# The four order tables of a recurrent stage written anew

## The chip, the cores and the metric

One core of one Trainium2 chip runs the whole program. The metric is the time of one execution on the device, in microseconds (us), as the median of several runs. The engines are named as the profile names them: PE is TensorE (PEld its weight loads), DVE is VectorE, ACT is ScalarE, POOL is GpSimd, SP is SyncE.

## The reference

The program is one transformer block: a layer norm with modulation, an attention in which three small weight matrices per head are trained while the sequence is read, a projection, and a mixture of 64 experts with a shared one. The change lies in the middle part, the recurrence. One step of it, for a chunk of 64 tokens:

```python
gate = ki @ w0_
hb = ki @ w2_
sg = silu(gate)
hidden = sg * hb
dhidden = vi @ w1_.transpose(0, 2, 1)
dhbm = dhidden * sg
dgate = dhidden * hb
dgba = silu_backprop(dgate, gate)
w1g = newtonschulz5(jnp.einsum('bch,bcd->bhd', hidden * lr1i, vi))
w0g = newtonschulz5(jnp.einsum('bcd,bch->bdh', ki * lr0i, dgba))
w2g = newtonschulz5(jnp.einsum('bcd,bch->bdh', ki * lr2i, dhbm))
w1_ = w1_ + w1g
...
w1_ = w1_ / (jnp.linalg.norm(w1_, axis=1, keepdims=True) + 1e-05) * w1n
...
oi = silu(qi @ w0_) * (qi @ w2_) @ w1_
```

`newtonschulz5` divides a 128 x 128 gradient by its norm and twice takes `A = X @ X.T`, `Bm = b*A + c*(A @ A)`, `X = a*X + Bm @ X`, in bf16. Behind the recurrence each token's output is normalised, projected, gated, added to the input and normalised again; logits of the 64 experts follow, the best six are picked, and the token's row is written to the buffers of these experts.

## The kernel before

The recurrent stage is `phase_fast_weights`. It has two tiles, x = 0 and x = 1, that are in flight together. In each of 16 iterations a tile is one chunk of 64 tokens for two sequences and two heads, so four matrices (Q) for each of the three weights, which are called lots: W0, W2, W1. While one tile makes its gradients, the other goes through its Newton-Schulz steps, and then they change parts. So an iteration has two halves.

The stages of one tile, by their names in the code: `gate`, `hidden_base` and `hidden_back` are the products of the tokens with the weights; `both`, `token_dg`, `token_dhb` and `token_hid` on DVE make the token factors; `grads_0` to `grads_3` (line 792) make the gradients in PSUM. ACT copies them to X, DVE squares them, PE turns them (`turn`, L828), `row_sums` and `totals` add up the norms, `root` on POOL (L1364) takes the power, and `norms` on DVE (L1169 to 1173) the reciprocals. Then come `gram` (X X^T, L848), `a` (DVE, L1179), `poly` (L853, 854, 856), `b` (DVE, L1183), `x2` and `x2t` (L873, L866), and the second step, whose copies are ACT's (all on line 979): `gram2` (L879), `a2`, `poly2`, `b2`, `last` (L890). `update` (DVE, L1188) adds to the weight, `square` (ACT, L1011), `row_norms` (DVE, L1192), `row_root` (POOL, L1369), `factors` and `renorm` (DVE, L1205; POOL, L1374) scale its rows, and `back` (L901) turns it.

The side work of a tile that was finished an iteration or more ago runs between these: `read` (L910) and `output` (L920) are the products that read the weights, `turn_o` (L929), `project` (L939), `turn_x` (L947), and `logits` (L964, 966, 967) are PE's, `o_scale` (L1044), `o_square`, `o_keep`, `h_keep` and `l_keep` ACT's, `gate_x`, `norm_x` (L1232, 1234), `rows_x`, `pick` and `place` DVE's, `root_o`, `root_x` and `send` (L1359) POOL's. A send is one indirect DMA of 128 rows into the experts' buffers; in a half there are six of them, as one (part 0), four in a row (part 1) and one (part 2).

Products of a lot write a PSUM bank of their own, `prod`. What has none (`turn`, `x2`, the `back` of W1 and all the side work) shares two banks, `spare` 0 and 1, in the order of PE's table: `spare_bank` (L754) makes PE wait until the one that used the bank before it has been copied out.

What sets the order is four tables, `PE_ORDER`, `ACT_ORDER`, `DVE_ORDER` and `POOL_ORDER`. An entry is a stage's name, its tile, a lag in iterations, a lot, and for spare users the bank. `in_order` (L661) walks an engine's table 22 times and calls each entry for iteration `it - lag` if that is in range:

```python
for it in range(ITS + 6):
    for name, x, lag, *lot in order:
        if 0 <= it - lag < ITS + SIDE_LATE.get(name, 0):
            stages[name](x, it - lag, *lot)
```

Each engine executes its list strictly in that order, and waits on semaphores that the other engines raise.

Of the kernel before, what the change touches and what calls it, by code (L numbers as in the profile page):

```python
# [463 lines left out]


PE_ORDER = (
    ("gate", 0, 0), ("logits", 0, 3, 1), ("poly", 1, 1, 0), ("poly", 1, 1, 1), ("poly", 1, 1, 2), ("x2", 1, 1, 0, 1),
# [11 lines left out]
    ("last", 0, 0, 0), ("grads_0", 1, 0), ("project", 1, 2, 0), ("back", 1, 1, 2, 1), ("grads_1", 1, 0),  # L479
    ("last", 0, 0, 1), ("grads_2", 1, 0), ("turn", 1, 0, 0, 1), ("grads_3", 1, 0), ("turn", 1, 0, 1, 0),  # L480
    ("last", 0, 0, 2), ("gram", 1, 0, 0), ("turn", 1, 0, 2, 1), ("row_sums", 1, 0), ("gram", 1, 0, 1),
    ("turn_x", 0, 2, 1), ("totals", 1, 0), ("read", 1, 1, 0), ("back", 0, 0, 0), ("gram", 1, 0, 2), ("back", 0, 0, 1),
# [16 lines left out]
DVE_ORDER = (
    ("renorm", 0, 1, 1), ("norm_x", 1, 3), ("norms", 1, 1), ("a", 1, 1, 0), ("a", 1, 1, 1), ("a", 1, 1, 2),  # L500
    ("b", 1, 1, 0), ("b", 1, 1, 1), ("row_norms", 0, 1, 2), ("b", 1, 1, 2), ("read", 1, 2, 0), ("place", 1, 4),
    ("factors", 0, 1, 2), ("gate", 0, 0), ("slope", 0, 0), ("slope_2", 0, 0), ("both", 0, 0), ("token_dg", 0, 0),
    ("rows_x", 1, 3), ("token_dhb", 0, 0), ("update", 1, 1, 0), ("token_hid", 0, 0), ("row_norms", 1, 1, 0), ("update", 1, 1, 1), ("squares", 0, 0, 0), ("gate_x", 0, 2, 0), ("squares", 0, 0, 1),
    ("factors", 1, 1, 0), ("squares", 0, 0, 2), ("row_norms", 1, 1, 1), ("row_sums", 0, 0), ("renorm", 1, 1, 0),
    ("totals", 0, 0), ("update", 1, 1, 2), ("pick", 0, 3), ("factors", 1, 1, 1), ("renorm", 1, 1, 1),
    ("norm_x", 0, 2), ("norms", 0, 0), ("a", 0, 0, 0), ("a", 0, 0, 1), ("a", 0, 0, 2), ("b", 0, 0, 0),
    ("b", 0, 0, 1), ("row_norms", 1, 1, 2), ("b", 0, 0, 2), ("read", 0, 1, 0), ("place", 0, 3), ("factors", 1, 1, 2),
    ("gate", 1, 0), ("slope", 1, 0), ("slope_2", 1, 0), ("both", 1, 0), ("token_dg", 1, 0), ("rows_x", 0, 2),
    ("token_dhb", 1, 0), ("update", 0, 0, 0), ("token_hid", 1, 0), ("row_norms", 0, 0, 0),
    ("update", 0, 0, 1), ("squares", 1, 0, 0), ("gate_x", 1, 2, 0), ("squares", 1, 0, 1), ("factors", 0, 0, 0),  # L510
    ("squares", 1, 0, 2), ("row_norms", 0, 0, 1), ("row_sums", 1, 0), ("renorm", 0, 0, 0), ("totals", 1, 0),
    ("update", 0, 0, 2), ("pick", 1, 3), ("factors", 0, 0, 1),
)
# [1613 lines left out]
```

## Time and profile before

| what | value |
|---|---|
| time, median of 3 runs | 1797.34 us (1796.62 to 1799.48) |
| the profiled execution, its own time | 1798.54 us |
| its span in the profile | 1796.4 us |
| mean granted clock of PE, share of full speed | 0.957 |
| busy, share of the span: PE, DVE, ACT, POOL | 89%, 64%, 49%, 46% |
| the recurrent stage, first to last root on POOL | 161.8 to 890.6 us |

A row of the timeline gives the start, the duration, the engine, the line, the operation with output and input tile, the form and the count of like instructions taken together; in brackets, how long the engine stood idle before it and what ended that. "issue" is a release that the profile does not show, "remote" a semaphore whose setter it does not find. Busy PE is no measure of PE at its peak, since products overlap: the next begins before the one before has ended.

### The profile page before, as it was taken

How to read it: one execution, taken by the hardware profiler on the slowest of the kernel's cores; microseconds unless marked ns; L12 is line 12 of the kernel's file. 1: busy time of each engine (PE TensorE's matmuls, PEld its weight loads, DVE VectorE, ACT ScalarE, POOL GpSimd, SP SyncE). 2: the span in 40 equal slices, each digit the busy share in tenths (PEclk: the TensorE clock that was granted, in tenths of full speed). 3: DMA queues.
4: the chain of work that ended last, by engine and by line, in shares of the span. 5: the costliest groups of instructions: out<-in, count | busy, mean ns of one | idle time of the engine just before them, and what ended most of it. 6: DMA issues, size and time to landing. Idle time of an engine off the chain costs nothing. (4 is left out here: it accounts for less than half of the span.)

```text
span 1796.4 us, 40820 instructions
## 1 busy us (share of the span) xinstructions
PE 1597.5 (89%) x11171; PEld 1192.5 (66%) x11235; DVE 1147.8 (64%) x4093; ACT 882.8 (49%) x2156; POOL 820.1 (46%) x882
## 2 busy tenths in 40 slices
PE   7995889888888888889852999999999999998996
PEld 4664677666666666667641777777777777776764
DVE  5664788877877788888864554444444444433876
ACT  4773666666666666666641333333333333332221
POOL 2332434656566566666675233333333333332333
PEclk9996999999999999999975999999999999999999
DMA  3864444444444532232224555555555556324997
GB/s 133 257 222 142 130 142 126 151 152 137 131 151 144 160 94 82 82 90 87 67 100 149 150 163 163 165 163 161 156 164 164 153 164 194 90 56 100 268 275 184
DMA packets 260030, 263.25 MB, mean 147 GB/s; under 512 B 83564, under 2 KB 231386, under 8 KB 259825
## 3 DMA queue, kind: packets, MB, share of 16 engines
q1 hardware_dynamic: 196016, 170.45, 32.8%
q0 software_dynamic: 21504, 51.18, 8.1%
q10 hardware_dynamic: 42304, 39.08, 8.1%
q8 instruction: 105, 1.72, 0.4%
q14 instruction: 101, 0.82, 0.2%
HBM read 141.78 MB, written 127.18 MB: 150 GB/s over the span
## 5 line engine op out<-in xcount | busy, mean ns | idle before, releaser
L1700 POOL DMA_INDIRECT scratch_y<-e_eo,e_goes x256 | 252.0, 985 | 408.4 <-ACT e_eo L1790 337.0
L1726 PE MATMUL e_psGU<-wgu,e_xT 128*128 x1024 | 352.9, 467 | 4.2 <-ACT e_xT L1783 2.6
L1834 DVE COPY e_hT<-e_psH 88x256 f32<-88x256 f32 x256 | 107.7, 421 | 338.9 <-PE e_psH L1735 269.6
L1742 PE MATMUL e_psD<-wd,e_hT 88*128 x1024 | 263.6, 379 | 0.0
L1726 PEld LDWEIGHTS e_psGU<-wgu,e_xT 128*128 128x128 f32 x1024 | 186.6, 190 | 89.9 <-issue 21.5
L1369 POOL TENSOR_TENSOR f_wnr<-f_wss,f_half 128x4 f32<-128x4 f32 x96 | 110.2, 1148 | 243.9 <-DVE f_wss L1192 243.3
L1359 POOL DMA_INDIRECT scratch_buf<-rows,dest x180 | 186.4, 1035 | 44.0 <-issue 44.0
L1779 ACT ACTIVATE e_sgm<-e_psGU 128x176 f32<-128x176 f32 x256 | 81.3, 318 | 237.4 <-PE e_psGU L1726 205.9
L1742 PEld LDWEIGHTS e_psD<-wd,e_hT 88*128 88x128 f32 x1024 | 173.8, 190 | 14.3 <-issue 0.3
L1790 ACT ACTIVATE e_eo<-e_psD 128x256 f32<-128x256 f32 x256 | 98.4, 384 | 162.5 <-issue 97.9
L1712 PEld LDWEIGHTS e_psX<-ident,e_xg 128*128 128x128 f32 x512 | 72.4, 142 | 78.4 <-issue 40.2
L1712 PE MATMUL e_psX<-ident,e_xg 128*128 128x128 f32 x512 | 98.5, 274 | 10.7 <-DMA e_xg<-scratch_buf 10.7
L1783 ACT ACTIVATE e_xT<-e_psX 128x256 f32<-128x256 f32 x256 | 97.2, 380 | 6.0 <-issue 5.7
L1011 ACT ACTIVATE f_wsq<-f_WT 128x512 f32<-128x512 f32 x96 | 60.7, 632 | 68.7 <-DVE f_WT L1188 63.5
L856 PEld LDWEIGHTS prod<-f_A 128*128 128x128 bf16 x768 | 59.8, 99 | 46.6 <-issue 2.2
L284 PE MATMUL q_psQ<-q_wq,q_hT 128*128 128x512 f32 (+1 forms) x256 | 90.1, 496 | 0.0
L979 ACT ACTIVATE f_X<-spare 128x512 bf16<-128x512 f32 x96 | 57.4, 598 | 65.3 <-PE spare L873 65.3
L854 PE MATMUL prod<-f_A,f_beta_i 128*128 128x512 bf16 x192 | 73.8, 384 | 17.0 <-DVE f_A L1179 8.1
L1856 DVE TENSOR_TENSOR e_hh<-e_psGU,e_sgm 128x176 f32<-128x176 f32 x256 | 84.9, 332 | 5.6 <-ACT e_sgm L1779 5.5
L2023 DVE SCALAR_TENSOR_TENSOR c_acc<-c_g,wk,c_acc 128x256 f32<-128x256 f32 x160 | 78.6, 491 | 5.7
L979 ACT ACTIVATE f_B<-prod 128x512 bf16<-128x512 f32 x96 | 56.9, 594 | 45.1 <-remote 26.2
L856 PE MATMUL prod<-f_A 128*128 128x128 bf16 x768 | 75.0, 221 | 0.0
(303 smaller groups left out, 3772.5 us busy)
## 6 DMA issues: line engine op xcount, KB each, us to landing
e_xg<-scratch_buf ACTq DMA_DIRECT2D x256, 132.0 KB
scratch_y<-f_blank SPq DMA_DIRECT2D x64, 384.0 KB
c_g<-scratch_y SPq DMA_DIRECT2D x64, 384.0 KB, 11.2
scratch_qkvT<-q_tT SPq DMA_DIRECT2D x16, 768.0 KB, 5.1
wgu<-in_wgT SPq DMA_DIRECT2D x64, 176.0 KB
wgu<-in_wuT SPq DMA_DIRECT2D x64, 176.0 KB
wd<-in_wdT SPq DMA_DIRECT2D x64, 176.0 KB
scratch_buf<-f_blank SPq DMA_DIRECT2D x65, 132.0 KB, 1.9
```

The source lines that it names most:

```text
L284: mm = pe.matmul(psQ[:, u, lo:hi], hT[:, b % 2, k, u, :], wq[:, k, lo:hi], start=(k == 0), stop=(k == KD - 1))
L856: mm = pe.matmul(dst[:, q, :], a[:, x, m, q, :], a[:, x, m, q, :], start=False, stop=(q == Q - 1))
L979: act.activation(dst, src, ACT.Copy, scale=scale).then_inc(done.sem, 1)
L1359: pool.indirect_dma_start(out=T["buf"], out_offset=bass.IndirectOffsetOnAxis(dest[:, i, k:k + 1], 0), in_=rows[:, i % RR, :], in_offset=No ...
L1369: pool.tensor_tensor(wnr[:, x, cols], wss[:, x, cols], half[:, 0:Q], ALU.pow).then_inc(wn1[x].sem, 1)
L1700: pool.indirect_dma_start(out=T["y"], out_offset=bass.IndirectOffsetOnAxis(goes[:, n:n + 1], 0), in_=eo[:, n % OB, :], in_offset=None, bou ...
L1712: mm = pe.transpose(psX[:, j % 2, k * P:(k + 1) * P], xg[j % GB][:, k * P:(k + 1) * P], ident[:, :])
L1726: mm = pe.matmul(psGU[:, j % 2, 0:2 * F], xT[:, j % 2, k, :], wgu[:, bass.ds(buf, 1), k, :].rearrange("p b n -> p (b n)"), start=(k == 0), ...
L1742: mm = pe.matmul(psD[:, j % 2, 0:D], hT[0:FH, j % 2, k, :], wd[0:FH, buf, k, :].rearrange("p b n -> p (b n)"), start=(k == 0), stop=(k == 1))
L1783: act.activation(xT[:, j % 2, :, :].rearrange("p k t -> p (k t)"), psX[:, j % 2, 0:KD * P], ACT.Copy).then_inc(xd, 1)
L1790: act.activation(eo[:, b % OB, :], psD[:, b % 2, 0:D], ACT.Copy).then_inc(eod, 1)
L1834: v.tensor_copy(hT[0:FH, b, :, :].rearrange("p k t -> p (k t)"), psH[0:FH, b, 0:2 * P]).then_inc(htd, 1)
```

## The change

The entries of the four tables stay what they are (84, 64, 72 and 20, no instruction is added or taken away), but their order is new, and some lags with it because the point where a table begins has been moved. The two halves of an iteration, which were alike before, are now ordered differently. In the lines of the changed kernel everything below the tables is two lines further down.

On PE, ahead of and around `project`, which writes spare bank 0 from `wproj` (f_B2 and f_X2 are the second step's factor and matrix of the tile in Newton-Schulz, f_dg and f_dhb token factors of the other tile, f_WT a weight to be turned). Before, in every half:

```order
L856 MATMUL prod<-f_A2 128x128 x4
L890 MATMUL prod<-f_B2,f_X2 128x128 x4
L792 MATMUL prod<-f_dg,f_kv 128x128 x2
L939 MATMUL spare<-wproj,f_onT 128x256 x2
L901 MATMUL spare<-ident,f_WT 128x128 x4
L792 MATMUL prod<-f_dhb,f_kv 128x128
```

Now, in the half whose gradients are tile 0's:

```order
L858 MATMUL prod<-f_A2 128x128 x4
L892 MATMUL prod<-f_B2,f_X2 128x128 x8
L794 MATMUL prod<-f_dg,f_kv 128x128 x2
L794 MATMUL prod<-f_dhb,f_kv 128x128
L794 MATMUL prod<-f_dg,f_kv 128x128
L794 MATMUL prod<-f_dhb,f_kv 128x128
L794 MATMUL prod<-f_dg,f_kv 128x128
L903 MATMUL spare<-ident,f_WT 128x128 x4
L941 MATMUL spare<-wproj,f_onT 128x256 x2
```

Two lots of `last` now stand in a row, and `project` has moved behind `grads_1` and the `back` of W1. In the other half `project` and that `back` stand directly behind the three `poly2`, ahead of `grads_0`, and `gram2` of lot 2 stands behind `hidden_back`.

On ACT, the copies of the second step in the same place (f_X2 from spare is the copy of `x2`, f_A2 and f_B2 those of `gram2` and `poly2`, f_ob and f_on the side work of the output). Before:

```order
L979 ACTIVATE f_A2<-prod 128x512
L979 ACTIVATE f_ob<-spare 128x256
L979 ACTIVATE f_A2<-prod 128x512
L1034 ACTIVATE f_on,f_oss<-f_ob 128x128 x2
L979 ACTIVATE f_B2<-prod 128x512
L1052 ACTIVATE f_onT<-spare 128x256
L979 ACTIVATE f_B2<-prod 128x512
L979 ACTIVATE f_X2<-spare 128x512
L979 ACTIVATE f_B2<-prod 128x512
```

Now, in the half whose gradients are tile 0's:

```order
L981 ACTIVATE f_A2<-prod 128x512
L981 ACTIVATE f_X2T<-prod 128x512
L981 ACTIVATE f_ob<-spare 128x256
L981 ACTIVATE f_X2<-spare 128x512
L981 ACTIVATE f_A2<-prod 128x512 x2
L981 ACTIVATE f_B2<-prod 128x512 x3
L1036 ACTIVATE f_on,f_oss<-f_ob 128x128 x2
L1054 ACTIVATE f_onT<-spare 128x256
```

The copy of the third `x2`, which frees spare bank 0, has moved from between the last two copies of `poly2` to ahead of two copies of `gram2`.

On POOL, one half around `root`, the power of f_ssb's norms (f_wnr is a row root, f_vary the side work's roots). Before:

```order
L1359 DMA scratch_buf<-rows,dest 123008x264 x4
L1369 TENSOR_TENSOR f_wnr<-f_wss,f_half 128x4
L1336 TENSOR_SCALAR f_vary<-f_oss 128x2
L1338 TENSOR_TENSOR f_roots<-f_vary,f_mhalf 128x2
L1359 DMA scratch_buf<-rows,dest 123008x264
L1369 TENSOR_TENSOR f_wnr<-f_wss,f_half 128x4
L1364 TENSOR_TENSOR f_nb<-f_ssb,f_half 128x12
```

Now:

```order
L1361 DMA scratch_buf<-rows,dest 123008x264 x4
L1338 TENSOR_SCALAR f_vary<-f_oss 128x2
L1340 TENSOR_TENSOR f_roots<-f_vary,f_mhalf 128x2
L1371 TENSOR_TENSOR f_wnr<-f_wss,f_half 128x4 x2
L1366 TENSOR_TENSOR f_nb<-f_ssb,f_half 128x12
L1361 DMA scratch_buf<-rows,dest 123008x264 x2
```

The send that stood between the two row roots, ahead of the root, has moved behind the root, where it makes a pair with the first send of the next half; the output's root has moved ahead of both row roots. In the half of the other tile the side work's root (`root_x`) stands between the root and that pair.

Besides, on PE `logits` moved from behind `gate` to between `read` and the second `back` (for half 0: behind `back` lot 0 and `read`), `gram` of lot 2 from between the two `back` to behind `gate`, and `turn_o` by one place. On ACT `o_scale` moved from between the first copies of `x2` and `x2t` to behind `l_keep`. On DVE `norm_x` moved from between `renorm` and `norms` to ahead of the last `squares`, `pick` to just ahead of or behind `factors` of lot 1, and `place`, `rows_x` and the token products changed places. One line of each table, before and now:

```diff
 PE_ORDER = (
-    ("last", 1, 1, 0), ("grads_0", 0, 0), ("project", 0, 2, 0), ("back", 0, 1, 2, 1), ("grads_1", 0, 0),
+    ("poly2", 1, 1, 1), ("poly2", 1, 1, 2), ("last", 1, 1, 0), ("last", 1, 1, 1), ("grads_0", 0, 0),
+    ("grads_1", 0, 0), ("back", 0, 1, 2, 1), ("project", 0, 2, 0), ("grads_2", 0, 0), ("turn", 0, 0, 0, 1),
...
 ACT_ORDER = (
-    ("o_square", 1, 2), ("b2", 1, 1, 0), ("o_keep", 0, 2, 1), ("b2", 1, 1, 1), ("x2", 1, 1, 2, 0), ("b2", 1, 1, 2),
+    ("x2", 1, 1, 1, 1), ("a2", 1, 1, 0), ("x2t", 1, 1, 2), ("output", 1, 2, 1), ("x2", 1, 1, 2, 0), ("a2", 1, 1, 1),
...
 DVE_ORDER = (
-    ("norm_x", 0, 2), ("norms", 0, 0), ("a", 0, 0, 0), ("a", 0, 0, 1), ("a", 0, 0, 2), ("b", 0, 0, 0),
+    ("row_norms", 1, 1, 1), ("norm_x", 0, 2), ("squares", 0, 0, 1), ("squares", 0, 0, 2), ("factors", 1, 1, 0),
...
 POOL_ORDER = (
-    ("row_root", 0, 1, 1), ("root", 1, 1), ("root_x", 1, 3), ("row_root", 0, 1, 2), ("send", 0, 0, 0),
+    ("root", 1, 1), ("send", 1, 1, 2), ("send", 0, 0, 0), ("root_x", 1, 3), ("row_root", 0, 1, 2), ("renorm", 0, 1),
```

## Rows read from the trace of the kernel before

**Rows 1.** The root's instructions by line: count, ns, first and last start.

```profile
L1364 POOL TENSOR_TENSOR f_nb<-f_ssb,f_half x32: 2257/2257/2267, 161.8 to 890.6; 128x12 bf16<-128x12 bf16 x32
```

**Rows 2.** Busy time of the sends (L1359) on POOL by stretch.

```profile
161.80:310.80 149.00, 5.43 (x5) 0.95 0.44 136
310.80:655.80 345.00, 86.28 (x84) 0.97 0.46 141
655.80:818.40 162.60, 43.92 (x42) 1.00 0.28 84
818.40:890.60 72.20, 18.93 (x18) 0.93 0.25 77
```

**Rows 3.** Busy time by stretch: length, PE, PEld, DVE, ACT, POOL, clock, DMA, GB/s.

```profile
161.80:310.80 149.00, 133.35 (x1416) 102.91 (x1430) 115.28 (x306) 99.99 (x217) 58.23 (x55) 0.95 0.44 136
310.80:655.80 345.00, 297.00 (x3056) 229.73 (x3084) 273.68 (x814) 221.53 (x505) 206.30 (x211) 0.97 0.46 141
655.80:818.40 162.60, 143.61 (x1527) 112.02 (x1541) 136.82 (x407) 110.08 (x252) 104.33 (x106) 1.00 0.28 84
818.40:890.60 72.20, 66.06 (x657) 51.33 (x662) 58.94 (x176) 47.08 (x108) 44.60 (x45) 0.93 0.25 77
```

**Rows 4.** PE's timeline in one half: start, duration, line, tiles, idle before.

```profile
710.58 0.40 PE L879 MATMUL prod<-f_X2T 128*128 128x128 bf16 x4 [0.39 <-ACT f_X2T L979]
...
715.41 0.39 PE L856 MATMUL prod<-f_A 128*128 128x128 bf16 x4
715.63 0.39 PE L890 MATMUL prod<-f_B,f_X 128*128 128x128 bf16 x4
715.95 0.71 PE L792 MATMUL prod<-f_dg,f_kv 64*128 64x128 f32 x4
717.35 1.10 PE L939 MATMUL spare<-wproj,f_onT 128*128 128x256 f32 x4 [0.70 <-issue]
...
723.25 0.44 PE L836 MATMUL prod<-f_ones_b,f_sq 128*128 128x1 bf16 x12 [0.32 <-DVE f_sq L1156]
...
727.91 0.66 PE L901 MATMUL prod<-ident,f_WT 128*128 128x128 f32 x4 [0.77 <-DVE f_WT L1205]
...
729.09 0.66 PE L964 MATMUL spare<-wgate,f_h2T 128*128 128x64 f32 x4
```

**Rows 5.** ACT's timeline in the same half.

```profile
716.12 0.60 ACT L979 ACTIVATE f_B<-prod 128x512 bf16<-128x512 f32 x1 [0.86 <-PE prod L856]
716.62 0.59 ACT L979 ACTIVATE f_X<-spare 128x512 bf16<-128x512 f32 x1
```

**Rows 6.** DVE's timeline in the same half.

```profile
714.68 0.61 DVE L1111 SCALAR_TENSOR_TENSOR f_pp<-prod,f_lr,f_us 128x128 f32<-128x128 f32 x2 [1.45 <-PE prod L764]
...
718.37 0.69 DVE L1188 TENSOR_TENSOR f_WT<-prod,f_WT 128x512 f32<-128x512 f32 x1 [1.12 <-remote]
...
727.78 0.42 DVE L1232 BATCH_NORM_STATS2 f_stats<-f_x 128x6 f32<-128x256 f32 x1
...
728.33 0.14 DVE L1169 TENSOR_SCALAR f_nb<-f_nb 128x12 bf16<-128x12 bf16 x1
...
728.97 1.89 DVE L1179 TENSOR_TENSOR f_A<-prod,f_r 128x512 bf16<-128x512 f32 x3
```

**Rows 7.** POOL's timeline in the same half.

```profile
713.28 1.01 POOL L1359 DMA_INDIRECT scratch_buf<-rows,dest  x1 [0.16 <-issue]
...
717.35 0.96 POOL L1359 DMA_INDIRECT scratch_buf<-rows,dest  x1 [0.30 <-issue]
...
725.38 2.26 POOL L1364 TENSOR_TENSOR f_nb<-f_ssb,f_half 128x12 bf16<-128x12 bf16 x1
```

**Rows 8.** PE's timeline in a long half of the second stretch.

```profile
549.59 2.04 PE L939 MATMUL spare<-wproj,f_onT 128*128 128x256 f32 x4 [2.17 <-issue]
```

**Rows 9.** Busy time just behind that: columns as in rows 3.

```profile
549.70:552.90 3.20, 3.20 (x12) 2.40 (x14) 1.90 (x4) 1.60 (x3) 0.82 (x1) 0.50 0.29 101
```

**Rows 10.** Waits of the second stretch: us in total, times, longest.

```profile
PE spare L939 <- issue: 13.3, 11, 2.4
```

More of the change, by code:

```diff
@@ L475 @@
-    ("gate", 1, 0), ("logits", 1, 3, 1), ("poly", 0, 0, 0), ("poly", 0, 0, 1), ("poly", 0, 0, 2), ("x2", 0, 0, 0, 1),
[3 rows of a table removed]
[L479 to L482, printed above, removed]
+    ("poly2", 0, 1, 1), ("poly2", 0, 1, 2), ("project", 1, 3, 0), ("back", 1, 2, 2, 1), ("grads_0", 1, 1),
@@ new lines @@
+    ("grads_1", 1, 1), ("grads_2", 1, 1), ("last", 0, 1, 1), ("grads_3", 1, 1), ("turn", 1, 1, 0, 1),
+    ("row_sums", 1, 1), ("turn", 1, 1, 1, 0), ("gram", 1, 1, 0), ("last", 0, 1, 2), ("turn", 1, 1, 2, 1),
+    ("gram", 1, 1, 1), ("totals", 1, 1), ("back", 0, 1, 0), ("turn_x", 0, 3, 1), ("read", 1, 2, 0),
+    ("logits", 0, 3, 1), ("back", 0, 1, 1), ("gate", 0, 0), ("gram", 1, 1, 2), ("poly", 1, 1, 0), ("poly", 1, 1, 1),
+    ("poly", 1, 1, 2), ("x2", 1, 1, 0, 1), ("x2t", 1, 1, 0), ("x2t", 1, 1, 1), ("hidden_base", 0, 0),
@@ new lines @@
+    ("x2", 1, 1, 1, 1), ("x2t", 1, 1, 2), ("gram2", 1, 1, 0), ("gram2", 1, 1, 1), ("x2", 1, 1, 2, 0),
+    ("output", 1, 2, 1), ("poly2", 1, 1, 0), ("gram2", 1, 1, 2), ("hidden_back", 0, 0), ("turn_o", 0, 2, 1),
+    ("poly2", 1, 1, 1), ("poly2", 1, 1, 2), ("last", 1, 1, 0), ("last", 1, 1, 1), ("grads_0", 0, 0),
+    ("grads_1", 0, 0), ("back", 0, 1, 2, 1), ("project", 0, 2, 0), ("grads_2", 0, 0), ("turn", 0, 0, 0, 1),
+    ("grads_3", 0, 0), ("turn", 0, 0, 1, 0), ("gram", 0, 0, 0), ("turn", 0, 0, 2, 1), ("row_sums", 0, 0),
@@ new lines @@
+    ("last", 1, 1, 2), ("gram", 0, 0, 1), ("totals", 0, 0), ("turn_x", 1, 3, 1), ("back", 1, 1, 0), ("read", 0, 1, 0),
+    ("logits", 1, 3, 1), ("back", 1, 1, 1), ("gate", 1, 0), ("gram", 0, 0, 2), ("poly", 0, 0, 0), ("poly", 0, 0, 1),
+    ("poly", 0, 0, 2), ("x2", 0, 0, 0, 1), ("x2t", 0, 0, 0), ("x2t", 0, 0, 1), ("hidden_base", 1, 0),
+    ("x2", 0, 0, 1, 1), ("gram2", 0, 0, 0), ("x2t", 0, 0, 2), ("gram2", 0, 0, 1), ("x2", 0, 0, 2, 0),
+    ("output", 0, 1, 1), ("poly2", 0, 0, 0), ("turn_o", 1, 2, 1), ("hidden_back", 1, 0), ("gram2", 0, 0, 2),
@@ L483 @@
+    ("last", 0, 0, 0),
 )
 ACT_ORDER = (
[5 rows of a table removed]
-    ("square", 1, 1, 1), ("xt", 0, 0, 1, 0), ("xt", 0, 0, 2, 1), ("square", 1, 1, 2), ("h_keep", 1, 3, 1),
[5 rows of a table removed]
[6 rows of a table added]
+    ("read", 0, 1, 0), ("w", 1, 1, 1), ("l_keep", 1, 3, 1), ("o_scale", 1, 2), ("gate", 1, 0), ("x2", 0, 0, 0, 1),
[4 rows of a table added]
 )
 DVE_ORDER = (
-    ("renorm", 0, 1, 1), ("norm_x", 1, 3), ("norms", 1, 1), ("a", 1, 1, 0), ("a", 1, 1, 1), ("a", 1, 1, 2),
-    ("b", 1, 1, 0), ("b", 1, 1, 1), ("row_norms", 0, 1, 2), ("b", 1, 1, 2), ("read", 1, 2, 0), ("place", 1, 4),
@@ L502 @@
[L502 to L505, printed above, removed]
@@ L511 @@
-    ("squares", 1, 0, 2), ("row_norms", 0, 0, 1), ("row_sums", 1, 0), ("renorm", 0, 0, 0), ("totals", 1, 0),
-    ("update", 0, 0, 2), ("pick", 1, 3), ("factors", 0, 0, 1),
+    ("totals", 1, 1), ("pick", 1, 4), ("factors", 0, 1, 1), ("renorm", 0, 1, 1), ("norms", 1, 1), ("a", 1, 1, 0),
+    ("a", 1, 1, 1), ("a", 1, 1, 2), ("b", 1, 1, 0), ("b", 1, 1, 1), ("row_norms", 0, 1, 2), ("b", 1, 1, 2),
+    ("read", 1, 2, 0), ("gate", 0, 0), ("factors", 0, 1, 2), ("slope", 0, 0), ("slope_2", 0, 0), ("place", 1, 4),
@@ new lines @@
+    ("rows_x", 1, 3), ("both", 0, 0), ("token_dg", 0, 0), ("token_dhb", 0, 0), ("update", 1, 1, 0),
+    ("token_hid", 0, 0), ("update", 1, 1, 1), ("row_norms", 1, 1, 0), ("squares", 0, 0, 0), ("gate_x", 0, 2, 0),
+    ("row_norms", 1, 1, 1), ("norm_x", 0, 2), ("squares", 0, 0, 1), ("squares", 0, 0, 2), ("factors", 1, 1, 0),
+    ("row_sums", 0, 0), ("renorm", 1, 1, 0), ("totals", 0, 0), ("update", 1, 1, 2), ("factors", 1, 1, 1),
+    ("pick", 0, 3), ("renorm", 1, 1, 1), ("norms", 0, 0), ("a", 0, 0, 0), ("a", 0, 0, 1), ("a", 0, 0, 2),
@@ new lines @@
+    ("b", 0, 0, 0), ("b", 0, 0, 1), ("row_norms", 1, 1, 2), ("b", 0, 0, 2), ("read", 0, 1, 0), ("factors", 1, 1, 2),
+    ("place", 0, 3), ("gate", 1, 0), ("slope", 1, 0), ("token_hid", 1, 0), ("slope_2", 1, 0), ("rows_x", 0, 2),
+    ("both", 1, 0), ("update", 0, 0, 0), ("token_dg", 1, 0), ("token_dhb", 1, 0), ("gate_x", 1, 2, 0),
+    ("row_norms", 0, 0, 0), ("norm_x", 1, 2), ("squares", 1, 0, 0), ("update", 0, 0, 1), ("factors", 0, 0, 0),
+    ("squares", 1, 0, 1), ("squares", 1, 0, 2), ("row_norms", 0, 0, 1), ("row_sums", 1, 0), ("renorm", 0, 0, 0),
@@ L520 @@
+    ("send", 0, 0, 1), ("root_o", 1, 2), ("row_root", 1, 1, 0), ("row_root", 1, 1, 1), ("root", 0, 0),
+    ("root_x", 0, 2), ("send", 0, 0, 2), ("send", 1, 0, 0), ("row_root", 1, 1, 2), ("renorm", 1, 1),
+    ("send", 1, 0, 1), ("root_o", 0, 1), ("row_root", 0, 0, 0), ("row_root", 0, 0, 1),
 )
```

12 lines of the change are left out of this document (1 added, 11 removed), and 24 rows, old and new, of tables (ACT_ORDER, PE_ORDER).

## The prediction

> **What bounds the kernel now.** The change touches one stage, so I first read the stage's length and pace. The root of the gradient norms on POOL (L1364) runs once for each tile: 32 times, started from 161.8 to 890.6 us [rows 1]. I call the stretch from one root to the next a half (half an iteration): 728.8 / 31 = 23.51 us on average. Everything before 161.8 and after about 900 us runs the same code before and after. The sends by stretch tell how many halves each has, since POOL sends six times in a half once sends flow: 84 / 6 = 14 halves in 310.8 to 655.8, 42 / 6 = 7 in 655.8 to 818.4, 18 / 6 = 3 behind that, so 7 in the first stretch with 5 sends in all [rows 2]. By the lengths in [rows 3] a half takes 21.29, 24.64, 23.23 and 24.07 us in the four stretches. The reader is to see two things there. TensorE (PE) is the fullest engine: in the third stretch, at full clock, it is busy 143.61 of 162.60 us, while VectorE (DVE) has 136.82, that is 19.55 us of each 23.23. And the stretch without sends is the quickest, although its granted clock is 0.95.
>
> Next I read one clean half of the third stretch on each engine. PE's idle time is in few places [rows 4]: 0.70 ahead of project (L939), 0.77 ahead of the second back (L901 at 727.91, released by DVE's renorm), 0.39 ahead of the first gram2 (L879, released by ScalarE's f_X2T), 0.32 ahead of row_sums (L836). A stall also costs the overlap of like products: 715.41 + 0.39 ends 0.17 after the next start at 715.63, so about 0.17 more for each: 2.18 + 4 x 0.17 = 2.86 us of 23.23.
>
> Project's stall is the instructive one. "Issue" hides its cause: project writes spare bank 0, which the eviction of x2 lot 2 has to free. That copy starts on ScalarE (ACT) at 716.62 and ends at 717.21; it stands in the queue behind f_B at 716.12, which waited 0.86 for the product of poly2 lot 1 [rows 5]. DVE shows a second wait of the same moment: update lot 0 starts at 718.37 after 1.12 with the releaser "remote", though last lot 0 ran at 715.63 and ended at 716.02 [rows 4, 6]. So the news that these products are finished came about a microsecond and more late. POOL then was in its row of four sends, 713.28 to 718.31 [rows 7]. In a half of the second stretch project's stall is 2.17, and the granted clock is 0.50 in the 3.2 us behind it [rows 8, 9]; over that stretch project waited 13.3 us in 11 cases [rows 10]. I read this as follows: while POOL sends, PE's completion signals reach the others late. Which part of the chip delays them no row tells; the words "held signal" below mean only this delay.
>
> **The change part by part.** No instruction comes or goes; the four tables are written anew. In what follows "half A" is the one whose gate is of tile 0 and "half B" the other; the two were alike before and differ now.
>
> *Spare bank 0 and project.* The eviction of x2 lot 2 now stands ahead of the a2 copies (half A) or of the second b2 (half B), and project stands later, behind back lot 2 (A) or behind both poly2 (B). Its bank is free some 2 us early, so the stall goes: 0.70 + 0.17 = 0.87 in the clean half, and 13.3 / 14 + 0.13 = about 1.1 in a half of the second stretch [rows 10]. What is late next: in half A, last lot 1 now follows last lot 0 at once. It needs f_B lot 1, whose copy ends at 716.12 + 0.60 = 716.72, while last lot 0 ends at 716.02: a stall of 0.70 again, plus the overlap. So in half A the clean gain is nil, and in a long half it is the one copy that no longer stands between (0.5, from 716.12 to 716.62). In half B gram2 lot 2 moved behind hidden_back, and poly2 lot 2 needs its copy; if that signal is held as f_B's was, it costs up to 0.86, if not, nothing. I take 0.4, the middle, as the four sends begin at about that product. The mean over A and B is 0.24.
>
> *Logits ahead of the second back, the last gram behind gate.* Back lot 1 waited 0.77 for DVE's renorm. Now the logits products, which ran behind it from 729.09 (0.66 us for the first four, then two short ones), run ahead of it: 0.77 + 0.17 = 0.94 gone. If the cover were gone (logits waits for DVE's pick, which now stands ahead of renorm) the 0.77 would return at logits.
>
> *gram2, row_sums and forms.* In half A the third x2t stands between, and o_scale is no longer between the copies, so 0.39 + 0.17 goes, in B by o_scale alone. In half A last lot 2 stands behind row_sums, and turn lot 2 ahead of it: 0.32 + 0.17 less some 0.2 that turns up at turn_x. The products stand so that float32 and bf16 meet twice less in a half; at such a place the overlap is 0.07 (715.63 + 0.39 against 715.95) and not 0.17: 2 x 0.1 = 0.2 [rows 4].
>
> For PE alone that is 0.24 + 0.94 + 0.56 + 0.3 + 0.2, about 2.2 us of 23.23, or 21.0 a half, with the held signals' part in it.
>
> *DVE.* Norm_x (727.78) ran between the root's end, 725.38 + 2.26 = 727.64, and norms at 728.33 [rows 6, 7]. It now runs before the squares, so norms can start some 0.5 sooner. Place, rows_x and the token products change seats at no cost: they fill what was idle ahead of `both` (1.45, waiting for hidden_back). DVE cannot do a half in less than 19.55 busy and, from laying its rows end to end, 0.8 of short gaps: an estimate of 20.35. To that come waits, both estimates: 0.7 for the root, in whose 2.26 only pick, factors and renorm are left to do, and 0.5 of the 1.45. That is 21.55, and 22.7 with the held signal of last lot 0 (1.12), whose place against the four sends is the same. DVE would then be the later engine of the two, 22.7 against 21.0, and I take 22.7 for the third stretch: a gain of 0.5 a half, between -2.05 (no held signal; the two tables laid out by these durations give 21.0 for A and 21.35 for B) and the loss below.
>
> *POOL.* The send that stood ahead of the last row root and the root is gone from there, so the root no longer queues behind it. Instead two sends stand right behind the root. Nothing waits on POOL there but root_x in half A, which has 8 us before rows_x needs it. What may wait is PE's signals in those 2.6 us: the last gram, the first poly. DVE's b lot 0 needs the first poly, but only after three a's, 1.89 us [rows 6]. From below this costs nothing, from above the 1.3 of a whole send for each half; I take 0.2, inside the 22.7.
>
> **The sum.** Third stretch: 7 x 0.5 = 3.5. Second: 14 x 1.0 = 14, because there project's stall averages 1.1 and drags the clock down in some halves. First: the held signals are absent, so the table gain should be near 2, but its halves already take 21.29 at a clock of 0.95, close to DVE's floor: 7 x 1.0 = 7. Last: 3 x 0.5 = 1.5. Together 26 us. The profiled execution took 1798.54, 1.2 above the median of 1797.34; 1797.3 - 26 = **1771 us**.
>
> **The rivals.**
> *No held signal at the new places (gain in full).* For it: many of the moved hand-overs lie before the four sends now. 7 x 1.0 + 24 x 2.05 = 56, and some 6 more from the halves whose clock no longer falls: 1735.
> *The stall only changes its name.* The kernel keeps two spare banks and one row of four sends in each half; project's wait becomes last lot 1's, and DVE's 22.7 grows to 23.2 with waits I don't see. Time 1797. The rows so far speak for it in half A only. The Trainium skill (Perfetto Trace Analysis, Optimization Strategy) says that the same gap coming again on the engine that should be full can mean too few buffers for the next tile; by that rule no order of the same two banks removes the stall, and the trace agrees as far as project waits for a bank, but the copy that frees it waits for something else [rows 5].
> *Slower: the two sends behind the root.* One mechanism: the last gram and the first poly end while these sends run; a2 and b lot 0 get their signals late, and with them x2, x2t and all that follows on PE. It decides from the point where the delay exceeds the gain of 0.5 to 1.0 a half; f_B's wait of 0.86 and project's of 2.17 [rows 5, 8] are the nearest rows. At 1.7 a half, between them, the gain of 0.8 (the mean over the 24 halves with sends) is turned into a loss of 0.9: 24 x 0.9 = 21.6, less the first stretch's 7, gives 1812. Against it: in the half shown the root's end and the first b are 3 us apart, with three a's between.
>
> **How the numbers follow.** Forecast (1755 to 1790) 0.55, gain in full 0.18, only a new name 0.10, slower 0.17. The measurement of this kernel can tell about 0.2% (3.6 us) from no change. Faster is 0.55 + 0.18 = 0.73; same 0.10; slower 0.17. For 8 in 10 the range goes down to the full gain, 1732, and up to where the name-only case and the small end of the slower one lie, 1803.
>
> **What would show it.** Right: project without an idle time ahead of it, back lot 1 likewise, halves of the third stretch at 22.7 and of the second at 23.6, f_B or last lot 1 as the waits that are left, DVE over 86% busy. No "remote" waits at all would mean the full gain. Wrong: long waits of DVE's a or b, or of PE's x2 and x2t, just behind the root, with POOL in L1361 beside them; or a first stretch, which hardly sends, that gains nothing, for then the order itself, not the sends, was misjudged.

## The result and the profile after

The changed kernel takes 1829.84 us (median of 10 runs, 1814.04 to 1846.3); the kernel before, run beside it, 1791.82 (1784.58 to 1805.08). The ratio is 1.0199 with a 95% interval of 1.0156 to 1.0242: two per cent slower, where a gain of 26 us was forecast. The ratio leaves out executions in the slow state; the bare medians give 1.021. The profiled execution took 1822.97, against 1798.54. The recurrent stage, from the first root to the last, has 749.6 us in place of 728.8, so it holds 20.8 of these 24.4 us.

The busy time of the changed kernel by stretch, from root to root with the same 7, 14, 7 and 3 halves as in [rows 3] (length, PE, PEld, DVE, ACT, POOL, granted clock, DMA share, GB/s):

```profile
162.10:305.10 143.00, 128.58 (x1408) 101.48 (x1419) 115.32 (x309) 100.24 (x217) 55.98 (x53) 0.95 0.46 140
305.10:661.20 356.10, 310.20 (x3054) 246.11 (x3081) 279.32 (x813) 221.76 (x504) 203.60 (x210) 0.90 0.44 137
661.20:836.80 175.60, 155.65 (x1529) 123.44 (x1542) 139.14 (x406) 110.57 (x252) 101.79 (x105) 0.90 0.27 78
836.80:911.70 74.90, 65.61 (x656) 52.57 (x663) 60.63 (x176) 47.54 (x108) 43.65 (x46) 0.91 0.25 75
```

The first stretch, with hardly a send, is 6.0 us shorter (149.0 before), as forecast. The other three are longer by 11.1, 13.0 and 2.7, and the granted clock has fallen to 0.90, 0.90 and 0.91 from 0.97, 1.00 and 0.93. Over the stage PE's busy time grew from 640.02 to 660.03, by 20.0, and its idle time from 88.8 to 89.6. So against the kernel before the loss shows as longer products, at the lower clock, and not as more waiting in sum; but one wait has become long. PE in a half B of the third stretch (the half whose gradients are tile 1's), start, duration, line, tiles, idle before:

```profile
698.60 1.08 PE L941 MATMUL spare<-wproj,f_onT 128*128 128x256 f32 x4
699.52 0.60 PE L903 MATMUL spare<-ident,f_WT 128*128 128x128 f32 x4
700.33 0.71 PE L794 MATMUL prod<-f_dg,f_kv 64*128 64x128 f32 x4 [0.21 <-DVE f_dg L1140]
700.87 0.45 PE L794 MATMUL prod<-f_dhb,f_kv 64*128 64x128 f32 x2
702.88 0.37 PE L794 MATMUL prod<-f_dg,f_kv 64*128 64x128 f32 x1 [1.56 <-remote]
...
706.25 0.61 PE L830 MATMUL spare<-f_identb,f_X 128*128 128x128 bf16 x4
707.56 0.46 PE L838 MATMUL prod<-f_ones_b,f_sq 128*128 128x1 bf16 x12 [0.70 <-DVE f_sq L1158]
```

And POOL at the same time:

```profile
697.00 1.05 POOL L1361 DMA_INDIRECT scratch_buf<-rows,dest  x1 [1.41 <-DVE rows L1287]
698.36 0.96 POOL L1361 DMA_INDIRECT scratch_buf<-rows,dest  x1 [0.30 <-issue]
699.63 0.96 POOL L1361 DMA_INDIRECT scratch_buf<-rows,dest  x1 [0.30 <-issue]
700.89 0.96 POOL L1361 DMA_INDIRECT scratch_buf<-rows,dest  x1 [0.30 <-issue]
```

grads_0 (the four products at 700.33) ends at 701.04. Inside grads_1, behind its first product pair, PE waits for the signal that it gave itself with the last product of grads_0 (by the code the semaphore `ghalf`; where the profile finds the setter of this wait, it names PE itself), and goes on at 702.88, 1.84 us after that product's end. POOL's row of four sends runs from 697.00 to 701.85. The clock before and behind that wait:

```profile
684.90:701.20 16.30, 15.23 (x156) 11.91 (x158) 14.96 (x45) 11.03 (x27) 10.89 (x11) 1.00 0.36 103
703.50:720.00 16.50, 15.58 (x104) 13.59 (x104) 9.03 (x28) 7.30 (x16) 6.99 (x7) 0.50 0.18 45
722.50:737.50 15.00, 13.06 (x148) 9.84 (x146) 12.54 (x39) 11.52 (x26) 8.93 (x10) 1.00 0.17 60
```

1.00, then 0.50 for 16.5 us, then 1.00 again. In these 16.5 us of half clock PE is busy for all but 0.9. The waits of the whole stage, total, times, longest, in the changed kernel:

```profile
PE prod L794 <- remote: 32.3, 18, 3.9
...
ACT f_Wn L981 <- remote: 23.6, 13, 2.5
...
DVE f_pg L1221 <- remote: 12.2, 7, 2.3
...
PE prod L794 <- PE prod L794: 3.9, 6, 1.3
```

And in the kernel before:

```profile
DVE f_WT L1188 <- remote: 35.4, 24, 2.3
ACT f_B L979 <- remote: 26.2, 20, 2.6
PE spare L939 <- issue: 17.9, 18, 2.4
PE prod L792 <- remote: 1.1, 2, 0.5
```

The long "remote" waits have changed places. Those of the kernel before stood at DVE's update and ACT's f_B, and with them went project's on PE; of these 0.5 us at update is left. The gradient products, which had 1.1 us in two cases, now have 32.3 in 18.

### The profile page after: what moved, and what is told of

Its sections match the earlier page's. It is cut to its first block and busy times, and to the rows that moved or that the text cites. A ratio compares the mean times of both kernels' runs of the same rounds, so it can differ in the third digit from the quotient of the medians.

```text
span 1820.8 us, 40820 instructions
## 1 busy us (share of the span) xinstructions
PE 1621.5 (89%) x11171; PEld 1224.8 (67%) x11235; DVE 1156.8 (64%) x4093; ACT 883.2 (49%) x2156; POOL 811.7 (45%) x882
## 5 line engine op out<-in xcount | busy, mean ns | idle before, releaser
L1361 POOL DMA_INDIRECT scratch_buf<-rows,dest x180 | 180.8, 1004 | 88.5 <-DVE rows L1287 45.7
L1371 POOL TENSOR_TENSOR f_wnr<-f_wss,f_half 128x4 f32<-128x4 f32 x96 | 103.9, 1082 | 187.0 <-DVE f_wss L1194 187.0
L1366 POOL TENSOR_TENSOR f_nb<-f_ssb,f_half 128x12 bf16<-128x12 bf16 x32 | 72.5, 2266 | 41.0 <-DVE f_ssb L1166 40.4
L794 PE MATMUL prod<-f_dg,f_kv 64*128 64x128 f32 x256 | 46.4, 303 | 43.2 <-remote 32.3
L981 ACT ACTIVATE f_X<-prod 128x512 bf16<-128x512 f32 x96 | 56.2, 601 | 57.0 <-PE prod L794 56.8
```

Of the source, the lines that this page charges most:

```text
L981: act.activation(dst, src, ACT.Copy, scale=scale).then_inc(done.sem, 1)
L1361: pool.indirect_dma_start(out=T["buf"], out_offset=bass.IndirectOffsetOnAxis(dest[:, i, k:k + 1], 0), in_=rows[:, i % RR, :], in_offset=No ...
L1371: pool.tensor_tensor(wnr[:, x, cols], wss[:, x, cols], half[:, 0:Q], ALU.pow).then_inc(wn1[x].sem, 1)
```

## The experiments

Theory 1: PE's signals come late while a row of sends runs; in the new order they are waited for where nothing covers them, by PE itself in grads_1, and the clock falls behind that idle time. Theory 2: the pair of sends behind the root does it (the slower rival of the prediction). Theory 3: the new order is slower by itself. A stage's length, idle time or clock is that of the one profiled execution of its run, which can lie some us beside the run's median. Where a run's time is compared, its ratio to the kernel before on the same chip is meant, since that one alone ranged from 1788 to 1800 us between these sets.

**Cover put back (e1_cover_b, e2_cover_ab).** The kernel before had project and the back of W1 between grads_0 and grads_1.

```diff
-    ("poly2", 0, 1, 1), ("poly2", 0, 1, 2), ("project", 1, 3, 0), ("back", 1, 2, 2, 1), ("grads_0", 1, 1),
+    ("poly2", 0, 1, 1), ("poly2", 0, 1, 2), ("grads_0", 1, 1), ("project", 1, 3, 0), ("back", 1, 2, 2, 1),
```

> The changed kernel with one edit of PE's order, in the half whose gradients are tile 1's (half B): project and the back of W1 go from ahead of grads_0 to between grads_0 and grads_1, where the kernel before had them. Theory 1 (PE waits for its own signal): in the changed kernel grads_1 waits 1.6 to 2.0 us in each half B for the completion of grads_0, which PE signals to itself and which comes late while POOL sends; project and back (1.4 us) used to cover that. Expected: the idle time ahead of the gradient products in half B falls below 0.5 us, the clock of the third stretch rises from 0.90 to 0.97 or more, the recurrent stage from 750 to about 725 us, the time from 1830 to about 1803. Theory 2 (the two sends behind the root): nothing is changed there, so the time stays within 5 us of 1830 whatever the idle time does. Theory 3 (the new order is slower by itself, by row_sums, last and x2t waits): the 1.6 us only move, time 1825 to 1835.

Measured: 1814.08 us, ratio 1.0105 (1.005 to 1.016); the stage 744.6 us at a clock of 0.92. By the ratio half the loss is gone, by the stage 5.0 of 20.8 us; about 1803 had been expected. PE's and DVE's rows of a half B, two fences:

```profile
748.95 0.39 PE L858 MATMUL prod<-f_A 128*128 128x128 bf16 x4
750.90 0.71 PE L794 MATMUL prod<-f_dg,f_kv 64*128 64x128 f32 x4 [1.56 <-DVE f_dg L1140]
751.53 0.70 PE L941 MATMUL spare<-wproj,f_onT 128*128 128x256 f32 x2
```

```profile
749.84 0.67 DVE L1190 TENSOR_TENSOR f_WT<-prod,firstT 128x512 f32<-128x512 f32 x1
750.43 0.41 DVE L1140 TENSOR_TENSOR f_dg<-prod,f_pp 128x256 f32<-128x256 f32 x1
```

In half B the wait for PE's own signal is gone: project follows grads_0 at once, and grads_1 no longer waits (in half A, which the edit leaves alone, it still does, 7.3 us "remote" in 4 cases over the stage). In its place grads_0 waits 1.56 us for token_dg, which DVE ends at 750.84, behind the update that its new order puts ahead of it. In the changed kernel project and back had covered that one, with 0.21 left over at 700.33. There are two waits on this stretch and one piece of work that covers 1.5 us (698.60 to 700.12 above).

e2_cover_ab does the same in half A too:

```diff
     ("poly2", 1, 1, 1), ("poly2", 1, 1, 2), ("last", 1, 1, 0), ("last", 1, 1, 1), ("grads_0", 0, 0),
-    ("grads_1", 0, 0), ("back", 0, 1, 2, 1), ("project", 0, 2, 0), ("grads_2", 0, 0), ("turn", 0, 0, 0, 1),
+    ("back", 0, 1, 2, 1), ("project", 0, 2, 0), ("grads_1", 0, 0), ("grads_2", 0, 0), ("turn", 0, 0, 0, 1),
```

> As the run before it, and in half A too: the back of W1 and project go from behind grads_1 to between grads_0 and grads_1. Theory 1: half A's idle time of 0.6 to 1.3 ahead of the gradient products goes as well; the stage about 718 us, the time about 1795, the fastest of the three. But project then stands earlier in half A, 0.8 us nearer to the copy that frees its bank; if it waits there, the time is that of the run before, 1803. Theories 2 and 3: 1825 to 1835.

Measured: 1852.93, ratio 1.0348 (1.0306 to 1.039), slower than the changed kernel. The stage has 781.6 us at a clock of 0.87. I had expected a gain or nothing. Half B is as in the run before: grads_0 waits for token_dg, 16.8 us in 11 cases. In half A the cover has only been moved from one wait to the next. PE's rows, and the clock ahead of the last one and behind it:

```profile
646.16 0.63 PE L903 MATMUL spare<-ident,f_WT 128*128 128x128 f32 x4 [0.55 <-ACT f_onT L1054]
...
649.44 0.37 PE L794 MATMUL prod<-f_dhb,f_kv 64*128 64x128 f32 x1 [0.93 <-PE prod L794]
...
650.69 0.38 PE L830 MATMUL spare<-f_identb,f_X 128*128 128x128 bf16 x4 [0.54 <-ACT f_Wn L981]
```

```profile
630.00:651.50 21.50, 18.77 (x195) 14.48 (x192) 17.18 (x51) 14.08 (x35) 13.43 (x15) 1.00 0.58 179
652.50:665.50 13.00, 12.86 (x83) 10.87 (x84) 7.58 (x25) 4.50 (x12) 6.02 (x6) 0.50 0.25 63
```

By the code grads_2 waits for a signal of grads_1 as grads_1 does for one of grads_0. In the changed kernel's half A the back of W1 and project stood ahead of grads_2 and covered that; now it is uncovered (0.93), and the back, earlier than before, waits for its bank (0.55). PE waits for itself 9.4 us in 11 cases in this stage. Three idle times of 0.5 to 0.9 us come together here, and 13 us of half clock follow, while the 1.56 of the half B before, at 622.71, left the clock at 1.00. PE's idle time in sum, 79.9 us, is less than the changed kernel's 89.6. No run fills these waits to show that the clock falls for them. Both misses say that neither of these two orders of PE mends the loss.

**Without sends (n_before, n_after).** The sends of the stage are taken out of both kernels, and the waits for their end. SP fills the experts' buffers with a constant behind the stage instead, so that only the stage is to be read.

```diff
-                    pool.indirect_dma_start(out=T["buf"], out_offset=bass.IndirectOffsetOnAxis(dest[:, i, k:k + 1], 0),
-                                            in_=rows[:, i % RR, :], in_offset=None).then_inc(rows_out[i % RR // 2], 16)
+                    pass
...
```

> The kernel before without the sends of the recurrent stage: POOL issues none of the 180 indirect DMAs, the experts' buffers are filled with a constant by SP after the stage instead, so the output is not the reference's and only the recurrent stage is to be read, from the first root to the last. Theories 1 and 2 (sends delay PE's signals): project's idle time of 0.7 to 2.2 us and the waits on "remote" are gone, halves of about 21.9 us, the stage 728.8 falls to about 680. Theory 3 (sends play no part): the stage stays at 715 or more.

> The changed kernel without the sends, as in the run before this one (the output is not the reference's; only the stage is read). Theories 1 and 2: no idle time ahead of grads_1, the clock as in the kernel before without sends, and the new order now quicker than the old one by about 0.8 us a half as in the first stretch: the stage about 655 us, 20 to 30 us shorter than the one of the run before. Theory 3: longer than that one by 10 to 20 us, as it is with sends.

The stage of the kernel before without sends, and then of the changed kernel without them (columns as above):

```profile
162.80:844.20 681.40, 629.93 (x6709) 480.99 (x6710) 581.32 (x1698) 474.24 (x1081) 256.73 (x266) 0.99 0.34 100
```

```profile
161.90:807.40 645.50, 615.87 (x6704) 487.15 (x6701) 586.25 (x1701) 475.19 (x1081) 257.45 (x265) 0.98 0.36 106
```

681.4 and 645.5: the new order is the quicker one by 35.9 us as soon as nobody sends; theory 3 falls. With their sends the old order needs 47.4 us more and the new one 104.1. PE's idle time is 51.5 and 29.6 us without sends, so these 47.4 are 37.3 of waiting and 10.1 of busy time, and the 104.1 are 60.0 and 44.2: the waits took back what the new order saves, and the longer products at the lower clock made the loss.

**POOL busy, but not sending (s_after).** In place of each send stands a small power of 128x4, as the row root is, each behind the end of the one before; the rest is as in n_after.

```diff
-                    pool.indirect_dma_start(out=T["buf"], out_offset=bass.IndirectOffsetOnAxis(dest[:, i, k:k + 1], 0),
-                                            in_=rows[:, i % RR, :], in_offset=None).then_inc(rows_out[i % RR // 2], 16)
+                    if j:
+                        pool.wait_ge(rows_out[0], j)
+                    pool.tensor_tensor(spin[:, :], half[:, 0:Q], half[:, 0:Q], ALU.pow).then_inc(rows_out[0], 1)
...
```

> The changed kernel without its sends, but with one small POOL instruction of the row root's kind (about 1 us) in the place of each, so that POOL is as busy as with them (the output is not the reference's; only the stage is read). If it is POOL's time and queue that matter: the stage 700 us or more, with the wait ahead of the gradient products. If it is the indirect DMA: the stage within 12 us of the 645.5 us without sends, no wait on "remote" ahead of the gradient products.

```profile
161.80:811.20 649.40, 611.42 (x6642) 489.87 (x6701) 586.67 (x1701) 475.50 (x1081) 410.83 (x414) 0.97 0.36 105
```

649.4 us with POOL as busy (410.83) as in the changed kernel (405.02). No "remote" wait is left in the stage. It is the indirect DMA, not POOL's time or queue. This is a single execution, but it stands 100 us below the changed kernel's 749.6 and 4 above the stage without any sends.

**Work in the idle time (e3_warm).**

```diff
                 grad(x, W2, 0, 0)
+                if x == 1 and it >= 4:
+                    for n in range(28):
+                        pe.matmul(bank(x, W1)[:, 2 + n % 2, :], identb[:, :], identb[:, :], start=True, stop=True)
                 pe.wait_ge(ghalf[x].sem, ghalf[x].at(it, 1))
```

> The changed kernel with 28 more small products (128x128 in bf16, about 1.5 us, results unused) put into grads_1 of tile 1, right ahead of the wait for grads_0's own signal, from the fifth iteration on. PE then works through the time in which it stood idle and no later start is wanted from it. Theory 1 (the wait costs mostly through the clock: after the idle time of half B the granted clock is 0.50 for 7 to 17 us): the clock of the stage rises from 0.91 to 0.95 or more and the stage falls from 750 to about 730 us, the time to about 1810. Rival (the idle time itself is the loss, the clock only goes along): the stage stays at 748 to 752, or is longer by up to 12 x 1.5 = 18 us where a wait was shorter than the added work.

Measured: 1804.03, ratio 1.0043 (1.0019 to 1.0067).

```profile
161.50:892.60 731.10, 655.75 (x6978) 519.78 (x7037) 592.63 (x1701) 480.27 (x1081) 406.16 (x414) 0.95 0.39 121
```

336 useless products make the kernel 1.5% quicker: the stage falls by 18.5 us to 731.1, the clock rises from 0.91 to 0.95. Nothing gets its input sooner in this kernel. So the idle time in half B costs mostly through the clock behind it: as that time is filled, 18.5 of the 20.8 us of the stage come back, and 1.6 of the 2.0 per cent by the ratios.

**The pair behind the root (e4_pool_old).** POOL's table as it was before, all else as changed.

```diff
-    ("root", 1, 1), ("send", 1, 1, 2), ("send", 0, 0, 0), ("root_x", 1, 3), ("row_root", 0, 1, 2), ("renorm", 0, 1),
+    ("row_root", 0, 1, 1), ("root", 1, 1), ("root_x", 1, 3), ("row_root", 0, 1, 2), ("send", 0, 0, 0),
...
```

> The changed kernel with POOL's table alone as it was before: one send ahead of the last row root and the root, one behind the second row root, instead of two behind the root. Theory 2 (the pair behind the root): b's second lot starts 0.8 us late in half B in the changed kernel against the same kernel without sends (6.59 against 5.76 us behind the root); with the old table that lateness goes, 12 to 24 halves x 0.8 = 10 to 20 us, time 1810 to 1820. Theory 1 (PE's wait for its own signal in the row of four sends): the row of four is as it was, the idle time of 1.6 to 2.0 ahead of the gradient products stays, and the clock with it: 1825 to 1835.

Measured: 1836.99, ratio 1.0217 (1.0172 to 1.0262), no gain at all, where theory 2 had 1810 to 1820; theory 2 falls. The pair did delay b: in the changed kernel its second lot waits in half B,

```profile
691.52 0.69 DVE L1185 SCALAR_TENSOR_TENSOR f_Bm<-prod,f_r 128x512 bf16<-128x512 f32 x1 [0.73 <-PE prod L858]
```

but the row of four is still there in e4_pool_old, and the gradient products still wait for "remote" 29.0 us in 15 cases, up to 3.7; the stage has 766.8 us at a clock of 0.88.

**The sends taken apart (f1_spread, f3_lag_only).** f1_spread has six parts of one send each, spread between POOL's other work, and a half later, so that no send waits for place; f3_lag_only has this last part alone.

```diff
-            parts = [lo + (hi - lo) * n // 6 for n in (0, 1, 5, 6)]
+            parts = [lo + (hi - lo) * n // 6 for n in range(7)]
...
-                more = max(0, min(TOPK * (h - 6) - 1, TOPK * (TT - LATE)) - sent)
+                more = max(0, min(TOPK * (h - 7), TOPK * (TT - LATE)) - sent)
...
+    ("root", 1, 1), ("root_x", 1, 3), ("send", 0, 0, 0), ("row_root", 0, 1, 2), ("send", 0, 0, 1), ("renorm", 0, 1),
+    ("send", 0, 0, 2), ("send", 0, 0, 3), ("root_o", 1, 2), ("send", 0, 0, 4), ("row_root", 1, 1, 0), ("send", 0, 0, 5),
+    ("row_root", 1, 1, 1),
...
```

> The changed kernel with the six sends of a half taken apart: one behind the root, one behind the next row root, two behind renorm, one behind the output's root, one between the last two row roots, and each a half later, so that none waits for place. Theory 1, with the row of four as what makes a signal late by 1.5 us and more: single sends hold a signal for at most some 0.5 us; idle time ahead of the gradient products below 0.6 us in both halves, the clock above 0.96, the stage 690 to 705 us, the time 1765 to 1780, faster than the kernel before. Rival (any send delays whatever is finished while it runs, rows or not): six delays instead of three, the stage 740 to 760, the time as the changed kernel's.

> The changed kernel with its own POOL table, the row of four included, and only the second part of f1_spread: every send a half later, so that none waits for place and the row of four starts right behind renorm, some 1 to 2 us sooner. Theory 1 (the row is what counts): waits of 1.5 us and more remain, now at last lot 0 and 1 or at grads_0 in place of grads_1; time 1805 to 1830. Rival (f1_spread was faster because the sends no longer wait and so run ahead of the gradient products): time 1750 to 1765, no waits on remote at the gradient products.

f1_spread: 1749.92, ratio 0.9752 (0.9729 to 0.9775). The same six sends, the same tables of PE, ACT and DVE: 2.5% faster than before in place of 2% slower, and more than I had expected. No "remote" wait is left in the stage (672.0 us, clock 0.96). f3_lag_only: 1843.15, ratio 1.0212 (1.0177 to 1.0247). The lag alone gains nothing, and the time lies above the 1805 to 1830 that I had expected; the row of four only strikes elsewhere. Its half A, ACT and then PE:

```profile
743.16 0.60 ACT L981 ACTIVATE f_B<-prod 128x512 bf16<-128x512 f32 x1 [1.23 <-PE prod L858]
744.64 0.60 ACT L981 ACTIVATE f_B<-prod 128x512 bf16<-128x512 f32 x1 [0.88 <-remote]
```

```profile
743.81 0.40 PE L892 MATMUL prod<-f_B,f_X 128*128 128x128 bf16 x4 [0.81 <-ACT f_B L981]
...
746.23 0.41 PE L794 MATMUL prod<-f_dg,f_kv 64*128 64x128 f32 x1 [1.16 <-PE prod L794]
```

Here last lot 1 waits 0.81 for the late f_B, and grads_1 1.16 for its own signal; POOL sent from 740.30 to 745.29.

**No two sends in a row (f4_singles), and both with the old order (f2_old_spread, f5_old_singles).** f4_singles takes apart the pair that f1_spread has behind renorm: the sends move up by one place each, the first to between root and root_x, and one alone is left behind renorm (one half of the table):

```diff
+    ("root", 1, 1), ("send", 0, 0, 0), ("root_x", 1, 3), ("send", 0, 0, 1), ("row_root", 0, 1, 2), ("send", 0, 0, 2),
+    ("renorm", 0, 1), ("send", 0, 0, 3), ("root_o", 1, 2), ("send", 0, 0, 4), ("row_root", 1, 1, 0), ("send", 0, 0, 5),
```

The other two have the PE, ACT and DVE tables of before: f2_old_spread with the POOL table and lag of f1_spread, f5_old_singles with those of f4_singles.

> As f1_spread, but no two sends in a row any more: the second one goes between root and root_x. Theory 1: the wait of last lot 1 in half A (0.3 to 1.1 us, with the copy f_B that waits for poly2 lot 1 while the pair of sends runs) falls below 0.2, 24 halves x 0.2 to 0.5 = 5 to 8 us, time 1740 to 1747. Rival: a send now runs right behind the root, at the first polynomials, and b waits there as in the changed kernel (0.8 us in half B): time 1750 to 1760.

> The kernel before (its PE, ACT and DVE tables) with the POOL table of the run with the sends taken apart (f1_spread). Theory 1 (the new order is quicker, the row of sends hides it): without sends the old order took 22.2 us a half against 20.6; so the stage about 22.6 x 24 + 149 = 690 us, the time 1755 to 1765: faster than the kernel before by 30 to 40 us, slower than f1_spread (1750) by 5 to 20. Rival (the order of the other three engines is worth nothing once the sends are apart): 1750 or less. Rival (the old order needs its own POOL table): 1785 or more.

> The kernel before (its PE, ACT and DVE tables) with the POOL table and the send lag of f4_singles. Theory 1 (no row of sends, no late signals; the new order is worth its 1.0 to 1.6 us a half): project's wait, still 0.7 in half of the halves with f2_old_spread, goes, halves of 22.3 us, the stage 149 + 24 x 22.3 = 684 us, the time 1760 to 1768, 30 to 38 us above f4_singles. Rival (the gain of f4_singles came from the sends alone): 1730 to 1740. Rival (the pair was harmless in the old order): 1776 as f2_old_spread.

Stage in us and ratio (interval) of all; below the first row the sends go a half later:

| sends in a half | old order: stage | old: ratio | new order: stage | new: ratio |
|---|---|---|---|---|
| row of four, as given | 728.8 | 1 | 749.6 | 1.0199 (1.0156 to 1.0242) |
| one pair, four single | 697.7 | 0.9872 (0.9852 to 0.9891) | 672.0 | 0.9752 (0.9729 to 0.9775) |
| six single | 681.3 | 0.9817 (0.9789 to 0.9845) | 655.6 | 0.9622 (0.9599 to 0.9645) |
| none | 681.4 | | 645.5 | |

f4_singles takes 1729.91 us beside 1799.91 of the kernel before, and is the fastest of all; I had expected 1740 to 1747. With the old order six single sends cost nothing (681.3 against 681.4 without any), with the new one 10.1 us. f2_old_spread (1776.16) was expected at 1755 to 1765 and missed: project still waits for the copy that frees its bank, 12.3 us in 16 cases, and in f5_old_singles, without the pair, it does not. f5_old_singles takes 1752.95 beside 1788.31. I had expected 1760 to 1768, which is 0.978 to 0.982 of the 1799.91 beside f4_singles; the ratio is in that range.

The stage of f4_singles:

```profile
160.40:816.00 655.60, 612.53 (x6641) 488.00 (x6700) 598.81 (x1701) 477.10 (x1081) 410.84 (x410) 0.98 0.43 134
```

## Why the prediction was wrong, point by point

**The step that failed** is "what is late next" under spare bank 0 and project. I went through the waits of last lot 1 and poly2 lot 2 and priced them at 0.87 and 0.4, and took project and back lot 2 for work that could stand anywhere. In the kernel before they stood between grads_0 and grads_1, and covered PE's wait for its own signal there. The code of grads_1 has that wait, and in two halves the trace of the kernel before shows what the cover left of it, 0.54 and 0.55 us. I overlooked these rows. The first:

```profile
739.20 0.71 PE L792 MATMUL prod<-f_dg,f_kv 64*128 64x128 f32 x4
...
741.34 0.48 PE L792 MATMUL prod<-f_dhb,f_kv 64*128 64x128 f32 x2
742.36 0.37 PE L792 MATMUL prod<-f_dg,f_kv 64*128 64x128 f32 x1 [0.54 <-remote]
```

grads_0 ends at 739.91, and grads_1 goes on 2.45 us later, with project and back between them. The change took the cover away, in half B by putting project and back ahead of grads_0, in half A by grads_0 and grads_1 in a row. In the changed kernel the gradient products wait 32.3 us for "remote" in 18 cases, up to 3.9, 1.56 in the half shown. So of the sum's terms only the first came near: 7.0 measured as 6.0, but 14, 3.5 and 1.5 as losses of 11.1, 13.0 and 2.7.

**The clock** had the wrong sign in the sum. I counted on it to rise in the second stretch as project's stall went. Idle times of 1.3 to 3.9 us at the gradient products took its place, one in each half of the second stretch and mostly in half B behind it, and the stage's clock fell from 0.97 to 0.91. Read in steps of half a microsecond, PE is at half clock for about 46 us of the stage before, 135 of the changed one's, and 67 with half B filled (e3_warm), which shows that this makes most of the loss. PE's idle time in sum was the same (88.8 and 89.6 us); where it lay was not. Not each such wait was followed by half clock: the half B from 737.5 has one of 1.54 us at 755.43 too, and it and the next half run at 1.00.

**The gain in full,** forecast as 2.05 a half without held signals: without sends the new order's halves take 20.04 (A) and 21.13 (B), 2.6 below the 23.23 of before. But the old order gains too when nobody sends, to 22.2, so that its own part is 35.9 us in 31 halves, 1.16 each. With single sends the new order has nearly all of it.

**Back lot 1 and gram2:** right. They run without idle time in the changed kernel, against 0.77 and 0.39 [rows 4]; here half B:

```profile
687.77 0.66 PE L903 MATMUL prod<-ident,f_WT 128*128 128x128 f32 x4
...
693.42 0.39 PE L881 MATMUL prod<-f_X2T 128*128 128x128 bf16 x4
```

**row_sums** was to lose its 0.32 in half A, and has 0.15 there at 736.10. In half B, for which nothing was forecast, it now has 0.70, because X lot 0 comes late from the gradients (707.56 in the row above). The sum of PE's terms counts the 0.3 of half A for every half; over both halves it is half of that.

**last lot 1 in half A:** forecast to stall as project had. It did not in the changed kernel, where the row of sends waits for place: in one half A it starts at 727.09, only 0.8 us ahead of last at 727.89, and last has no idle time. In f3_lag_only the row starts at 740.30, 2.3 us ahead of last, and the stall of 0.81 is there. The mechanism was right, the place of the sends was not.

**DVE at 22.7 a half as the later engine:** not so. It is busy 139.14 of 175.6 us in the third stretch, 79%, where over 86% was forecast; the halves take 25.1.

**The slower rival** had the pair of sends behind the root as its mechanism. Its wait is there, 0.73 in half B, but e4_pool_old takes the pair away and gains nothing. The kernel is slower by another mechanism of the same cause. **The rival that the stall only changes its name** came nearest to what happened, but its time, 1797, had no clock in it. The Trainium skill (Perfetto Trace Analysis, Optimization Strategy) takes a gap that keeps coming back on the fullest engine as a possible sign of too few buffers; with both spare banks as they were, f5_old_singles has no such gap at project, so here the runs decide for the late signal and against the banks.

## What to carry to other kernels

Before moving work away from a spot, read in the code what every instruction behind it waits for, the engine's own signals too: a wait that is covered leaves no row in the profile, or, as here, a short one in a few places, which is worth looking for. Where signals come late while something else runs, take that apart first, here rows of indirect DMAs into single ones between POOL's other work; the order of the other engines is judged only then. And PE's idle time in sum doesn't tell what it costs: here the same sum went with about 135 us at half clock in place of 46.
